# A mixture-of-experts layer on one core: smaller and moved clears, first half's search moved between other work, last weight casts moved, pairs' rows read back in halves

**Profile.** One profiled execution on the slowest core, in us unless ns is written; L12 is line 12 of the kernel. 1 busy time (PEld: TensorE's weight loads), 2 busy tenths in 40 slices (PEclk: granted clock), 3 DMA queues, 4 the chain that ended last, 5 costly groups with the idle time before them and its releaser, 6 DMA issues.

```text
span 142.0 us, 2461 instructions
## 1 busy us (share of the span) xinstructions
PE 107.3 (76%) x753; PEld 86.1 (61%) x753; DVE 104.0 (73%) x294; ACT 62.5 (44%) x127; POOL 78.6 (55%) x90
## 2 busy tenths in 40 slices
PE   5648999798976635969329799999999999982000
PEld 5434426364755423847227789999999999972000
DVE  6886679999969967689970477887788788762053
ACT  3112249988979603520000455565655556440000
POOL 4063960868686922000047777777777877787000
PEclk9975589999999995556986999999999999999555
DMA  4899950000000000450001222121221122111293
GB/s 108 162 297 356 332 189 0 5 0 0 0 0 7 0 0 0 143 152 3 0 9 53 55 55 55 51 46 39 59 43 37 46 48 42 37 41 32 60 273 111
DMA packets 10878, 10.46 MB, mean 74 GB/s; under 512 B 1902, under 2 KB 9203, under 8 KB 10866
## 3 DMA queue, kind: packets, MB, share of 16 engines
q1 hardware_dynamic: 8146, 7.09, 16.9%
q0 software_dynamic: 1472, 2.56, 7.6%
q10 hardware_dynamic: 1248, 0.66, 1.7%
HBM read 7.68 MB, written 3.08 MB: 76 GB/s over the span
## 4 chain that ended last, share of the span: by engine, by line
PE 49%; DVE 24%; ACT 10%; issue 8%; DMA 4%; POOL 2%; ACTq 1%; POOLq 0%; DVEq 0%
PE banks L1055 5%; PE banks L1046 5%; PE banks L1048 5%; PE banks L1067 5%; PE banks L1047 5%; ACT probsT L426 4%; PE banks L911 4%; PE banks L1069 4%; DMA y_pairs<-y_rows 3%; PE banks L879 3%; PE banks L948 3%; DVE rden L576 2%; ACT w L433 2%; PE banks L1031 2%; DVE in_lane L667 2%
## 5 line engine op out<-in xcount | busy, mean ns | idle before, releaser
L375 POOL DMA_INDIRECT xg<-x_rows,rows x23 | 22.3, 970 | 22.4 <-DVE rows L710 15.7
L379 POOL DMA_INDIRECT y_rows<-y,rows x23 | 23.0, 1000 | 7.0 <-issue 5.8
L340 POOL TENSOR_TENSOR w<-w_raw,w 128x1088 fp32r<-128x1088 f32 x8 | 20.0, 2506 | 9.3 <-ACT w L433 9.3
L796 DVE SCALAR_TENSOR_TENSOR h<-silu,share,banks 128x352 f32<-128x352 f32 x23 | 13.3, 579 | 6.1 <-ACT silu L485 6.1
L1046 PE MATMUL banks<-w,xg_hi 128*128 x46 | 16.8, 364 | 0.8 <-DVE xg_lo L791 0.8
L801 DVE TENSOR_TENSOR h_lo<-banks,h_hi 128x384 fp32r<-128x384 f32 x23 | 12.8, 557 | 5.3 <-ACT h_hi L489 5.3
L481 ACT CAST xg_hi<-banks 128x128 fp32r<-128x128 f32 x23 | 6.0, 267 | 22.7 <-PE banks L1031 22.5
L948 PE MATMUL banks<-w 128*128 128x512 f32 x34 | 13.2, 560 | 2.6 <-issue 2.6
L489 ACT CAST h_hi<-banks 128x384 fp32r<-128x384 f32 x23 | 11.1, 481 | 9.2 <-PE banks L1055 9.2
L1048 PE MATMUL banks<-w,xg_lo 128*128 x46 | 15.0, 325 | 0.0
L1047 PE MATMUL banks<-w,xg_hi 128*128 x46 | 14.8, 323 | 0.0
(11 more groups left out here) (149 smaller groups left out, 222.0 us busy)
## 6 DMA issues: line engine op xcount, KB each, us to landing
w_raw<-experts_w SPq DMA_DIRECT2D x4, 960.0 KB, 8.9
x_rows<-xn SPq DMA_DIRECT2D x4, 256.0 KB, 2.6
y_pairs<-y_rows SPq DMA_DIRECT2D x4, 128.0 KB, 3.2
y_pairs<-y_rows ACTq DMA_DIRECT2D x4, 128.0 KB, 3.7
out<-x SPq DMA_DIRECT2D x4, 128.0 KB, 1.8
w_raw<-experts_tail SPq DMA_DIRECT2D x4, 96.0 KB, 8.8
xg<-x_rows,rows POOLq DMA_INDIRECT x23, 2.7
y_rows<-y,rows POOLq DMA_INDIRECT x23, 2.3
```

The costliest lines, as they stand in the source:

```text
L340: pool.tensor_tensor(w[:, e, 1], w_raw[:, e, 1], f32(w[:, e, 0]), ALU.subtract).then_inc(w_lo_ready, 1)
L375: pool.indirect_dma_start(xg[:, b % GATHERED], None, x2_rows, bass.IndirectOffsetOnAxis(rows[:, b:b + 1], 0)).then_inc(gathered[b % GATHER ...
L379: pool.indirect_dma_start(y_rows, bass.IndirectOffsetOnAxis(rows[:, b:b + 1], 0), y[:, b % SCATTERED], None, bounds_check=PAIRS_ALL - 1, o ...
L796: dve.scalar_tensor_tensor(h[:, b % 2, 0:FF], silu[:, b % 2], share[:, b:b + 1], banks[:, GU_BANK + 2 * (b % 2) + 1, 0:FF], ALU.mult, ALU. ...
```

**Timings so far.**

- median of 3 runs: 144.92 us (144.72 to 145.41)
- the profiled execution's own time: 143.87 us
- its span in the profile: 142.0 us
- TensorE busy, matmuls: 107.3 us (76%)
- VectorE busy: 104.0 us (73%)
- GpSimd busy: 78.6 us (55%)
- ScalarE busy: 62.5 us (44%)
- mean granted clock of TensorE: 0.867 of full speed

**Task.**

```python
x = x + tanh(g_xattn[0]) * cross_attention(layernorm(x), ctx_512)      # softmax over 64 keys, 16 heads
xf = layernorm(x)
logits = xf @ switch_w.T + switch_b
topw, sel = jax.lax.top_k(logits, 2)
topw = jax.nn.softmax(topw, axis=-1)
we = jnp.sum(jax.nn.one_hot(sel, 8) * topw[:, :, None], axis=1)
h = jax.nn.silu(jnp.einsum('td,efd->tef', xf, gate_w)) * jnp.einsum('td,efd->tef', xf, up_w)
out = jnp.einsum('tef,edf->ted', h, down_w)
x = x + tanh(g_ffn[0]) * jnp.einsum('ted,te->td', out, we)
```

**Patch.**

- VectorE clears only the padding columns of h and one row of xg; GpSimd clears the padding of the weights, under a semaphore of its own.
- GpSimd, not VectorE, casts lanes_b and below_b, ahead of its weight subtractions.
- The casts and subtractions of the experts 6 and 7 come after the last copies of the probabilities, the subtractions in two parts each; the table load of ScalarE comes behind those casts.
- top_two is split into highest and indices, and router, highest, indices and counts of the first half are put elsewhere in VectorE's stream; experts_as_integers comes behind pair_rows.
- The warming matmuls go from 8, 16, 10 to 6, 16, 4; ranks(0) comes ahead of the first group of them, shares_by_lane ahead of the last.
- y_pairs is loaded in two transfers of 256 KB on each of the two queues, not four of 128 KB.

```diff
@@ -20,7 +20,7 @@
 PT_LAG = 2
-WARM = (8, 16, 10)
+WARM = (6, 16, 4)
 PROB_SLOTS = 4
@@ -172,7 +172,7 @@
         y = sb("y", [P, SCATTERED, D])
-        y_pairs = sb("y_pairs", [P, NB, 2, T * D])
+        y_pairs = sb("y_pairs", [P, NG, 2, GT * D])
         x2_rows = nc.dram_tensor("x2_rows", [PAIRS_ALL + 1, D], F32, kind="Internal").ap()
@@ -201,7 +201,8 @@
         zeroed, ident_ready, mask_ready = sem("zeroed"), sem("ident_ready"), sem("mask_ready")
-        iotas_ready, below_set, lanes_ready, below_ready, pads_cleared = sem("iotas_ready"), sem("below_set"), sem("lanes_ready"), sem("below_ready"), sem("pads_cleared")
+        iotas_ready, below_set, lanes_ready, below_ready = sem("iotas_ready"), sem("below_set"), sem("lanes_ready"), sem("below_ready")
+        pads_cleared, w_pads_cleared = sem("pads_cleared"), sem("w_pads_cleared")
         exponent_ready, consts_ready = sem("exponent_ready"), sem("consts_ready")
@@ -236,7 +237,7 @@
         hT_done, h_hi_ready, h_lo_ready, y_done, y_ready = sem("hT_done"), sem("h_hi_ready"), sem("h_lo_ready"), sem("y_done"), sem("y_ready")
-        pairs_loaded = [sem(f"pairs_loaded{b}") for b in range(NB)]
+        pairs_loaded = [sem(f"pairs_loaded{g}") for g in range(NG)]
         first_added, out_ready = sem("first_added"), sem("out_ready")
@@ -286,9 +287,9 @@
                 sp.wait_ge(scattered[i], 16 * len(range(i, BLOCKS, SCATTERED)))
-            for b in range(NB):
-                sp.dma_start(y_pairs[:, b, 0].rearrange("p (t d) -> p t d", d=D),
-                             rows_at(y_rows, 0, slice(b * T, (b + 1) * T))).then_inc(pairs_loaded[b], 16)
+            for g in range(NG):
+                sp.dma_start(y_pairs[:, g, 0].rearrange("p (t d) -> p t d", d=D),
+                             rows_at(y_rows, 0, of_group(g))).then_inc(pairs_loaded[g], 16)
             for b in range(NB):
@@ -315,6 +316,9 @@
                                pattern=[[KEYS, 2], [0, HD]], channel_multiplier=-1).then_inc(mask_ready, 1)
+            pool.wait_ge(mask_ready, 2)
+            pool.memset(w_raw[TAIL:P, :, 1, HEAD:ROW], 0.0).then_inc(w_pads_cleared, 1)
+            pool.wait_ge(w_pads_cleared, 1)
 
@@ -335,9 +339,12 @@
 
-            def lo_weights(e):
+            def lo_weights(e, parts=1):
                 pool.wait_ge(w_hi_ready, e + 1)
-                pool.tensor_tensor(w[:, e, 1], w_raw[:, e, 1], f32(w[:, e, 0]), ALU.subtract).then_inc(w_lo_ready, 1)
+                for n in range(parts):
+                    some = slice(n * ROW // parts, (n + 1) * ROW // parts)
+                    ins = pool.tensor_tensor(w[:, e, 1, some], w_raw[:, e, 1, some], f32(w[:, e, 0, some]), ALU.subtract)
+                ins.then_inc(w_lo_ready, 1)
 
@@ -359,15 +366,21 @@
                                pattern=[[1, P]], channel_multiplier=-1).then_inc(below_set, 1)
-            for e in range(E):
+            pool.wait_ge(iotas_ready, 1)
+            pool.tensor_copy(lanes_b[:], iota_s[:]).then_inc(lanes_ready, 1)
+            pool.wait_ge(below_set, 1)
+            pool.tensor_copy(below_b[:], below[:]).then_inc(below_ready, 1)
+            for e in range(E - 2):
                 lo_weights(e)
...
 
-            for g in range(NG):
-                ln2_rstd(g)
+            ln2_rstd(0)
+            for e in range(E - 2, E):
+                lo_weights(e, 2)
+            ln2_rstd(1)
 
@@ -427,7 +440,7 @@
             def hi_weights(e):
-                act.wait_ge(pads_cleared, 1)
+                act.wait_ge(w_pads_cleared, 1)
                 act.wait_ge(w_loaded[e // PER_LOAD], 16)
@@ -449,7 +462,7 @@
                     probsT_copy(j - PT_LAG + 1)
-                if 1 <= j <= E:
+                if 1 <= j <= E - 2:
                     hi_weights(j - 1)
@@ -468,11 +481,13 @@
 
+            x1T_copy(0)
+            for e in range(E - 2, E):
+                hi_weights(e)
             act.activation(table_scrap[:], tanh_g[:], ACT.Silu)
-            x1T_copy(0)
-            x1T_copy(1)
             ln2(0)
             tanh_of_gap(0)
+            x1T_copy(1)
             ln2(1)
@@ -500,9 +515,9 @@
                 act.wait_ge(scattered[i], 16 * len(range(i, BLOCKS, SCATTERED)))
-            for b in range(NB):
-                act.dma_start(y_pairs[:, b, 1].rearrange("p (t d) -> p t d", d=D),
-                              rows_at(y_rows, 1, slice(b * T, (b + 1) * T))).then_inc(pairs_loaded[b], 16)
+            for g in range(NG):
+                act.dma_start(y_pairs[:, g, 1].rearrange("p (t d) -> p t d", d=D),
+                              rows_at(y_rows, 1, of_group(g))).then_inc(pairs_loaded[g], 16)
 
@@ -513,9 +528,8 @@
             dve.memset(ones_blk[:], 0.0).then_inc(blk_cleared, 1)
-            dve.memset(h[:], 0.0)
-            dve.memset(xg[:], 0.0)
-            dve.memset(w_raw[TAIL:P, :, 1, HEAD:ROW], 0.0)
+            dve.memset(h[:, :, FF:FP], 0.0)
+            dve.memset(xg[0:1, 0], 0.0)
             dve.memset(restart[:], 1.0).then_inc(pads_cleared, 1)
@@ -616,13 +630,15 @@
 
-            def top_two(g):
+            def highest(g):
                 dve.wait_ge(logits_ready, g + 1)
...
                 dve.tensor_tensor(gap[:, of_group(g)], top[:, of_group(g), 0], top[:, of_group(g), 1], ALU.subtract).then_inc(gap_ready, 1)
+
+            def indices(g):
                 for t in range(g * GT, (g + 1) * GT):
@@ -702,6 +718,8 @@
                 dve.tensor_reduce(experts_f[:], passed[:], AX.X, ALU.add).then_inc(experts_f_ready, 1)
+
+            def experts_as_integers():
                 dve.wait_ge(experts_f_ready, 1)
@@ -755,26 +773,24 @@
             ln2_moments(0)
-            dve.wait_ge(iotas_ready, 4)
-            dve.tensor_copy(lanes_b[:], iota_s[:]).then_inc(lanes_ready, 1)
-            dve.wait_ge(below_set, 1)
-            dve.tensor_copy(below_b[:], below[:]).then_inc(below_ready, 1)
             dve.wait_ge(sums_done, 1)
...
             heads(NB - 1)
+            ln2_shift(0)
+            router(0)
+            highest(0)
             residual(1)
...
             ln2_moments(1)
-            ln2_shift(0)
-            router(0)
             logits_mean(1)
+            indices(0)
+            counts(0)
             ln2_shift(1)
             router(1)
-            top_two(0)
-            counts(0)
-            top_two(1)
+            highest(1)
+            indices(1)
             counts(1)
@@ -783,6 +799,7 @@
             pair_rows()
+            experts_as_integers()
             pair_shares()
@@ -823,10 +840,11 @@
                 x1_b = x1[:, b // BG, b % BG * T:(b % BG + 1) * T].rearrange("p t d -> p (t d)")
-                dve.wait_ge(pairs_loaded[b], 32)
-                dve.tensor_tensor(x1_b, x1_b, y_pairs[:, b, 0], ALU.add).then_inc(first_added, 1)
+                g, half = b // BG, slice(b % BG * T * D, (b % BG + 1) * T * D)
+                dve.wait_ge(pairs_loaded[g], 32)
+                dve.tensor_tensor(x1_b, x1_b, y_pairs[:, g, 0, half], ALU.add).then_inc(first_added, 1)
                 dve.wait_ge(first_added, b + 1)
-                dve.tensor_tensor(x1_b, x1_b, y_pairs[:, b, 1], ALU.add).then_inc(out_ready, 1)
+                dve.tensor_tensor(x1_b, x1_b, y_pairs[:, g, 1, half], ALU.add).then_inc(out_ready, 1)
 
@@ -1011,8 +1029,8 @@
             route(1)
+            ranks(0)
             keep_warm(WARM[0])
-            ranks(0)
             ranks(1)
@@ -1021,8 +1039,8 @@
                 skip_runtime_bounds_check_because="VectorE counts from zero and takes the minimum with E - 1")
+            shares_by_lane()
             keep_warm(WARM[2])
-            shares_by_lane()
 
```

**Effect.** Run time went down by 4.7%.

The kernel after takes 138.41 us (median of 4 runs, 137.82 to 138.57), the kernel before beside it 145.16 us: a ratio of 0.953, with a 95% interval from 0.949 to 0.957.

What follows compares the result with a forecast made beforehand. Three stretches were taken to set the end: start, middle, and GpSimd's gathers and scatters moving as a block with the row numbers. Gains of 2.5 + 3.2 + 2.1 = 7.8 us take 144.9 to about 137.1 us, range 135.0 to 139.3.

Steps and rivals of the forecast that it cites:

- The start: Start of the kernel: small clears, padding on GpSimd, leave statistics waiting only for x, by about 3.4 us; removes about 2.5 us.
- The middle: Last reciprocal of attention: about 3.2 us sooner with the cast of below on GpSimd and ScalarE's expert 6 cast later.
- The other 0.9 us: Before the last reciprocal: ScalarE's cast of expert 6, about 1 us, goes behind the last copies of the probabilities.
- The search: First half's search and count, 58.66 to 60.74 us, moved into waits for projection and second half's logits: 2.1 us more.
- The experts' stage: From the row numbers on, 46 gapless GpSimd gathers and scatters, about 59 us, move as a block with the row numbers.
- The extra lead: Entry to the experts: earlier shares and fewer warming matmuls start TensorE up to 1.8 us sooner, bringing almost nothing.
- the feared loss of clock: Experts' entry at half speed: six blocks cost about 11 us, under 3 us of slack, ending about 145.5; slower 0.03.
- The read back: At the end, two 256 KB transfers per queue save issues but deliver the first half later: zero, give or take 0.5 us.

**Why the prediction was right, and where two of its steps were wrong.**

The predicted time was 137.1 us with a range of 135.0 to 139.3; 138.41 us was measured. The direction and the main mechanism held: whatever brings the row numbers forward moves the experts' stage as a block. Two steps failed, and they missed on the same cause.

**The main cause.** The row numbers, which release GpSimd's gathers, come 7.02 us sooner (71.55 to 64.53 us), and the experts' stage follows them. Of this, 3.75 us come from the smaller clears at the start and 3.27 from moving the last two experts' weight casts and subtractions out of the way of the last reciprocal of attention, which starts 7.02 us sooner (49.91 to 42.89). Alone, the smaller clears gave 141.22 us beside 145.31, and the moved casts and subtractions 141.16 beside 144.97. About 1 us was lost again behind the row numbers.

**The start: right, undersized.** About 2.5 us were predicted from the clears on VectorE. The statistics started 2.71 us sooner. Another 1.04 us, which the prediction did not have, came with TensorE's clock: the mean granted clock from 9 to 19 us rose from 0.51 of full speed to 1.00, and what had gone was TensorE's idle time of 3.13 us between the matmuls of the keys and the first transposes, which now follow each other without a gap. The three traces with the old start have idle time of 2.88 to 3.18 us there and a granted clock of 0.51 to 0.53; the five with the new start have none there and a granted clock of 0.83 to 1.00. The first four score matmuls still took 2.08 us; the next four took 1.13 instead of 2.08, which is 0.95 of the 1.04 us. TensorE's rows, of the kernel before and then of the kernel after:

```profile
9.09 0.69 PE L855 MATMUL banks<-ident,xn 128*128 128x128 f32 x2 [3.13 <-DVE xn L549]
...
13.31 2.08 PE L879 MATMUL banks<-k_blk,qT 64*128 64x512 f32 x4 [0.47 <-ACT qT L412]
...
16.78 2.08 PE L879 MATMUL banks<-k_blk,qT 64*128 64x512 f32 x4
```

```profile
6.43 0.69 PE L873 MATMUL banks<-ident,xn 128*128 128x128 f32 x2
...
10.64 2.08 PE L897 MATMUL banks<-k_blk,qT 64*128 64x512 f32 x4 [0.47 <-ACT qT L425]
...
13.95 1.13 PE L897 MATMUL banks<-k_blk,qT 64*128 64x512 f32 x4
```

The next two rows are of the kernel before and of the kernel after, for that window (busy time of each engine, granted clock, DMA share, GB/s):

```profile
9.00:19.00 10.00, 9.44 (x35) 4.72 (x36) 6.46 (x27) 2.29 (x6) 6.86 (x13) 0.51 1.03 328
```

```profile
9.00:19.00 10.00, 9.53 (x36) 4.52 (x36) 7.76 (x13) 5.06 (x10) 7.55 (x20) 1.00 1.00 330
```

**The middle: right in size, wrong in the part that does it.** The prediction took 2.3 us of its 3.2 from moving the cast of below to GpSimd, as that cast stood at 2.50 us behind GpSimd's subtraction. The gain was 3.27 us (7.02 less 3.75). But with only the two casts moved to GpSimd, the last reciprocal came 0.60 us sooner: the small multiplication mean_part on VectorE then took 2.36 us, up to the end of the same subtraction. With only the last weights' casts and subtractions moved, the cast of below took 0.22 us on VectorE and the reciprocal came 3.20 us sooner. The other 0.9 us, expected from ScalarE's cast of expert 6 going behind the copies of the probabilities, held: in that run the reciprocal's matmuls ended 0.94 us sooner (47.59 to 46.65). The long cast was a victim; GpSimd's 4.99 us of subtractions across VectorE's path were the cause.

**The search: wrong, 0 us instead of 2.1.** The prediction took the first half's search and count, moved ahead in VectorE's stream, as free in VectorE's waits. From the last reciprocal to the row numbers both kernels took 21.64 us (71.55 less 49.91, 64.53 less 42.89). The first half's two small operations scaled and logits, of 32 elements a partition, met GpSimd's subtractions, which the same change had moved to just that place, and took 1.19 and 1.25 us instead of 0.19 each: 2.06 us, ahead of the residual on which everything after it hangs. The residual came 5.72 us after the reciprocal, and 3.62 before the change, 2.10 us more: the whole expected gain. The kernel before, where nothing of the first half stood between the two:

```profile
49.91 1.75 DVE L576 RECIPROCAL rden<-banks 128x256 f32<-128x256 f32 x1
...
53.53 0.75 DVE L583 SCALAR_TENSOR_TENSOR x<-banks,tanh_g,x 128x512 f32<-128x512 f32 x1 [1.42 <-PE banks L924]
...
56.01 0.19 DVE L613 TENSOR_TENSOR scaled<-centred,rstd 128x32 f32<-128x32 f32 x1
...
56.23 0.19 DVE L616 TENSOR_TENSOR logits<-scaled,swb 128x32 f32<-128x32 f32 x1
```

Two runs show it from both sides. With the search put back where it was, the residual came 4.38 us after the reciprocal and the kernel took 137.15 us, not more, of which 1.23 us lie ahead of the search. With the subtractions in eight parts instead of two, scaled and logits took 0.33 and 0.40 us, the stretch fell to 19.92 us and the time to 136.16 us.

The Trainium skill, SBUF — State Buffer, section "Who interferes with whom", states this as an exclusive lock: "A DVE instruction with two SBUF inputs contends with a GpSimd instruction that reads SBUF", and the loser is blocked for the whole instruction. The traces agree for the subtractions: scaled, logits and mean_part, with both inputs in SBUF, waited up to 2.36 us, while centred, with one input in PSUM, took 0.18 us in the midst of them, and shorter instructions made shorter waits. Two inputs are not the only way into such a wait: in the kernel before, the cast of below and the variance, each with one input in SBUF, took 2.50 us for 0.22 and 1.80 us for 0.17. The traces don't agree for every GpSimd instruction: beside the rstd of 1.02 us mean_part took 0.22 us.

**The experts' stage: right as a block, but not free.** The prediction moved this stage as a block with the row numbers, and feared that with fewer warming matmuls TensorE would enter it at half speed, for about six blocks. TensorE started the first block 8.18 us sooner (79.48 to 71.30), and its last result came only 6.42 us sooner. The extra lead was expected to be worth almost nothing, and it was spent: the granted clock was 0.57 from 70 to 76 us, the first block's multiplications starting 0.29 us apart where later ones started 0.16 apart. The last two scatters then waited 0.49 and 0.53 us where 0.30 was usual, and GpSimd's stage lost 0.51 us. That is the feared loss of clock, over about two blocks and not six. No run changes the warming matmuls alone, so that the fewer of them caused it isn't shown, but the traces bear on it. In the four with the old number and order the first block's multiplications started 0.16 us apart. Of the four with the new ones three had 0.29 us there, and their stage, from the first gather to the last scatter, took 58.50 to 58.69 us. The fourth, with the subtractions in eight parts, had 0.16 us, no wait over 0.30 us before its last scatters, and 58.08 us, which is what the kernel before took (58.05). So the loss goes with the clock at the entry, and the fewer warming matmuls do not bring it every time.

**The read back: just past its bound.** For loading y_pairs in two transfers on each queue instead of four, zero was predicted, give or take 0.5 us; from the first issue to the end of the last addition it took 7.42 us for 6.88, so 0.54 us were lost. With four transfers put back it took 7.00. The time alone doesn't settle this half microsecond (137.25 us, with an interval that overlaps), but all five traces with four transfers are shorter here than all three with two.

So the terms are 2.71 + 1.04 + 3.27 + 0.00 less 0.03 (row numbers to first gather) less 0.51 less 0.53 = 5.95 us of earlier additions, for the 7.8 forecast. The unforeseen clock made up half of the lost search, and that part of the agreement is luck.

**What to carry to other kernels.**

When a tiny VectorE instruction stands at microseconds, look at what GpSimd runs at its end: here, moving the victim handed the wait to a later one, and the cure was to move the GpSimd instruction or to cut it into short ones (0.43 us instead of 1.30). Before putting work into a wait, look at what the other engines will be doing there after the change, not before it. And when one engine's issue queue runs without a gap to the end, as the 46 gathers and scatters here, count a gain only by what brings its first instruction forward or its last one.

**What the runs showed of the hardware.**

A VectorE instruction of 32 elements a partition with both inputs in SBUF took 0.19 us or, beside a GpSimd subtraction, up to 2.36 us; it ended within 0.1 us of the end of a GpSimd instruction in each case (it took 0.33 to 0.40 us beside parts of 0.43 us).

The start of the kernel has a spread that has nothing to do with the edit: with the same code up to there, the first four score matmuls took 2.08 us in the kernel after and 1.13 us with the search put back, and the last reciprocal of attention followed 1.23 us sooner, while the granted clock of the records was 1.00 in both, from 4 to 19 us. What made these matmuls slow in one and fast in the other stays open. A difference of one microsecond between two kernels of this kind is better read from a stretch of the trace than from the medians.
